# Shifted products on GpSimd and a new order of work in a long-convolution and mixture-of-experts kernel

## The edit

GpSimd makes the shifted products of heads 1 to 31, each at the head of the step before its own, ahead of GpSimd's other work of that step. VectorE keeps those of head 0. Until the tiles start, units rotate through six PSUM banks instead of three, the second-half sums of the head before go behind units 2 and 3 and so behind the own products, the ranks go behind unit 4, unit 5 moves ahead of the turn of the rows, and the slots go behind q's sums. The start is rearranged: one load for taps and skips, all issued by SyncE, the first Toeplitz load ahead of the second head's c, units 0 and 1 of head 0 weighed earlier, and loads of the experts' weights spread over eight steps.

```diff
@@ -209,12 +209,30 @@
 BATCHES = {1: (4, 8)} | {4 * b - 3: (4 * b, 4 * b + 4) for b in range(2, NQ)}
 
 
+
+FREE = NU * opens(0)
+ALL_BANKS = YB + 3
+
+
+def bank_of(no):
+    return no % ALL_BANKS if no < FREE else no % YB
+
+
+def bank_free(no):
+
+    return max([i + 1 for i in range(max(0, no - 2 * ALL_BANKS), no) if bank_of(i) == bank_of(no)], default=0)
+
+
+def tile_bank_free(bank):
+    return max(i + 1 for i in range(FREE) if bank_of(i) == bank)
+
+
 def batch_count(h):
 
-    return 1 if h == 0 else 2 if h < 4 else 2 + h // 4
-
-
-def build(nc, x_t, x_turned, c_t, c_flat, taps, skip, w_r, w_a, w_b, consts, out_t):
+    return h + 1 if h < 2 else 3 if h < 4 else 3 + h // 4
+
+
+def build(nc, x_t, x_turned, c_t, c_flat, taps, w_r, w_a, w_b, consts, out_t):
 
     padded = nc.dram_tensor("padded_taps", [H, PAD], F32, kind="Internal").ap()
     sorted_x = nc.dram_tensor("sorted_rows", [ROWS, L], F32, kind="Internal").ap()
...
@@ -249,7 +266,8 @@
         qs = sb("qs", [P, 2, NB, REC])
         wt = sb("weighted", [P, NB, WREC])
         strips = wt[:, :, 0:W0].rearrange("p n (d c) -> p n d c", d=3)
-        kp = wt[0:H].rearrange("p n c -> p (n c)")[:, 0:PAD]
+        taps_mem = wt[0:H].rearrange("p n c -> p (n c)")
+        kp, skips = taps_mem[:, 0:PAD], taps_mem[:, PAD:PAD + 1]
         x2t = sb("x2_turned", [P, NB, CH])
         junk = qn
         total1, nmean1, dev1, ve1, rstd1, shift1 = (sb(n + "1", [P, H]) for n in ("total", "nmean", "dev", "ve", "rstd", "shift"))
@@ -289,6 +307,7 @@
         y_ps = [bank(f"y{i}") for i in range(YB)]
         t_ps, m_ps = bank("t_ps"), bank("m_ps")
         xg_ps, h_ps, o_ps = bank("xg_ps"), bank("h_ps"), bank("o_ps")
+        unit_ps = [*y_ps, xg_ps, h_ps, o_ps]
 
         s_first, s_const, s_taps, s_padd, s_padw = sem("first_consts"), sem("const_loaded"), sem("taps_loaded"), sem("padded_step"), sem("padded_written")
         s_wr, s_wa, s_wb = sem("router_loaded"), sem("wa_loaded"), sem("wb_loaded")
@@ -415,26 +434,30 @@
                 sp.wait_ge(s_afin, d - DENSE + 1)
                 sp.dma_start(out_t[d], x[:, d, :]).then_inc(s_out, 16)
 
+            sp.dma_start(taps_mem[:, P:PAD + 1], taps).then_inc(s_taps, 16)
             load_x(0)
             sp.dma_start(cst[:, 0:K_UP], consts[:, 0:K_UP]).then_inc(s_first, 16)
             load_c_row(0)
             load_c(0)
+            sp.wait_ge(s_padd, 1)
+            sp.dma_start(padded, kp).then_inc(s_padw, 16)
             load_x(1)
+            sp.wait_ge(s_padw, 16)
+            load_toeplitz(0)
+            load_c_row(1)
             load_c(1)
-            load_c_row(1)
             sp.dma_start(wr[:], w_r.rearrange("(c p) e -> p c e", p=P)).then_inc(s_wr, 16)
             sp.dma_start(cst[:, K_UP:NK], consts[:, K_UP:NK]).then_inc(s_const, 16)
             load_x(2)
-            load_x(3)
-            sp.wait_ge(s_padw, 16)
             load_x_turned(0)
-            for h in range(4, 8):
+            for h in range(3, 8):
                 load_x(h)
 
             def weights(s):
-                n = s - 3
-                if 0 <= n < NB:
+                n, inner = divmod(s - 3, 2)
+                if 0 <= n < NB and inner == 0:
                     sp.dma_start(wa[:, :, n, :], w_a[:, n * P:(n + 1) * P, :].rearrange("e p n -> p e n")).then_inc(s_wa, 16)
+                elif 0 <= n < NB:
                     part = slice(2 * n, 2 * n + 2)
                     sp.dma_start(wb[:, part], w_b[part].rearrange("e p n -> p e n")).then_inc(s_wb, 16)
                 if s == 2:
@@ -528,12 +551,29 @@
                     nc.gpsimd.indirect_dma_start(fetched_to[i][:, k, :], None, outputs_of[win],
                                                  bass.IndirectOffsetOnAxis(out_of[:, k, h:h + 1], 0)).then_inc(s_g[i], 16)
 
+            def products(h):
+                c, p = c_in[:, h % 2], pair[:, h % 2]
+                own = c[:, :, 0:CH]
+                pool.wait_ge(s_c[h % 2], 16 * (h // 2 + 1))
+                if h >= 2:
+                    pool.wait_ge(s_y, NU * (h - 1))
+                pool.wait_ge(s_prod, h)
+                nc.gpsimd.tensor_tensor(p[:, :, 0:D0].rearrange("p n (d c) -> p n d c", d=3), repeated(own), shifted(own, B), ALU.mult)
+                nc.gpsimd.tensor_tensor(p[:, :, D4:REC], c[:, :, 0:CH // 2], c[:, :, CH // 2:CH], ALU.mult).then_inc(s_prod, 1)
+
             nc.gpsimd.memset(minus_half[:], -0.5).then_inc(s_set, 1)
             nc.gpsimd.memset(zeros[:], 0.0).then_inc(s_set, 1)
-            pool.wait_ge(s_set, 2)
+            nc.gpsimd.memset(rstd1[:, 0:1], 1.0).then_inc(s_set, 1)
+            pool.wait_ge(s_set, 3)
+            power(shift1[:, 0:1], rstd1[:, 0:1], s_set)
+            pool.wait_ge(s_set, 4)
             scale1(0, 1, 1)
-            scale1(1, 4, 2)
+            scale1(1, 2, 2)
+            products(1)
+            scale1(2, 4, 3)
             for s in range(END):
+                if 2 <= s + 1 < H:
+                    products(s + 1)
                 if s % 2 and 0 <= (s - 3) // 2 < H // 2:
                     scale2((s - 3) // 2)
                 if s - 1 in BATCHES:
@@ -565,18 +605,20 @@
                 nc.scalar.copy(wt[:, half, W4 + CH // 2:WX], wt[:, half, W4:W4 + CH // 2]).then_inc(s_tail, 1)
 
             def moments1(h, turned):
+
+                off = xn[:, h, :] if h < XR else junk[:]
                 act.wait_ge(s_x[h % 8], 16 * (h // 8 + 1))
-                if turned:
+                if h >= XR:
                     act.wait_ge(s_qT, turned)
                 if count["dev2"]:
                     act.wait_ge(s_dev2, count["dev2"])
                 if h:
                     act.wait_ge(s_dev1, h)
-                nc.scalar.activation(junk[:], x[:, h, :], ACT.Copy, accum_out=total1[:, h:h + 1]).then_inc(s_mo1, 1)
+                nc.scalar.activation(off, x[:, h, :], ACT.Copy, accum_out=total1[:, h:h + 1]).then_inc(s_mo1, 1)
                 act.wait_ge(s_mo1, 2 * h + 1)
                 nc.scalar.mul(nmean1[:, h:h + 1], total1[:, h:h + 1], -1.0 / L).then_inc(s_mo1, 1)
                 act.wait_ge(s_mo1, 2 * h + 2)
-                nc.scalar.activation(junk[:], x[:, h, :], ACT.Square, bias=nmean1[:, h:h + 1], accum_out=dev1[:, h:h + 1])\
+                nc.scalar.activation(off, x[:, h, :], ACT.Square, bias=nmean1[:, h:h + 1], accum_out=dev1[:, h:h + 1])\
                     .then_inc(s_dev1, 1)
                 count["dev1"] = h + 1
 
@@ -687,18 +729,13 @@
                     if b is not None:
                         hidden_out(b)
 
-            act.dma_start(kp[:, P:PAD], taps).then_inc(s_taps, 16)
-            act.dma_start(skips[:], skip).then_inc(s_taps, 16)
-            act.wait_ge(s_padd, 1)
-            act.dma_start(padded, kp).then_inc(s_padw, 16)
             moments1(0, 0)
-            act.wait_ge(s_padw, 16)
-            act.dma_start(toep[:, 0, :], bass.AP(padded.tensor, 1, [[1, P], [1, L]])).then_inc(s_t[0], 16)
             norm_q(0)
             q_out(0)
-            for h in range(1, 4):
-                moments1(h, 1)
+            moments1(1, 1)
             norm_q(1)
+            for h in range(2, 4):
+                moments1(h, 2)
             for s in range(END):
                 if 1 <= s <= H:
                     copy_tails(s - 1, 1)
@@ -771,11 +808,11 @@
                     pe.wait_ge(s_prod, h + 1)
                     pe.wait_ge(s_d0, h + 1)
                 no = NU * h + u
-                if no >= YB:
-                    pe.wait_ge(s_wt, no - YB + 1)
+                if bank_free(no):
+                    pe.wait_ge(s_wt, bank_free(no))
                 lo, hi = UNITS[f]
                 for n in range(r + 1):
-                    product = pe.matmul(y_ps[no % YB][:, 0:hi - lo], toep[:, h % 2, (r - n) * P:(r - n + 1) * P],
+                    product = pe.matmul(unit_ps[bank_of(no)][:, 0:hi - lo], toep[:, h % 2, (r - n) * P:(r - n + 1) * P],
                                         pair[:, h % 2, n, lo:hi], start=(n == 0), stop=(n == r))
                 product.then_inc(s_y, 1)
 
@@ -820,6 +857,8 @@
 
             def turn_rows(t):
                 pe.wait_ge(s_xg[t % TR], 16 * (t // TR + 1))
+                if t == 0:
+                    pe.wait_ge(s_wt, tile_bank_free(YB))
                 if t:
                     pe.wait_ge(s_xe, t)
                 for n in range(NB):
...
@@ -972,7 +1013,8 @@
                     turn_c(s + 1)
                 experts(s, 1)
                 through_all(s, 1)
-                if s % QUAD == 1 and 0 <= (s - 5) // QUAD < NSQ:
+                routed = s % QUAD == 1 and 0 <= (s - 5) // QUAD < NSQ
+                if routed and s >= opens(0):
                     ranks((s - 5) // QUAD)
                 if this:
                     convolve(s, 2)
@@ -983,12 +1025,16 @@
                 through_all(s, 2)
                 if this:
                     convolve(s, 4)
+                if s < opens(0):
+                    if routed:
+                        ranks((s - 5) // QUAD)
```

(51 more changed lines are left out.)

## What the kernel has to compute

```python
x = x + _L0_xattn_ref(ctx_2048, ctx_2048, _layernorm(x, axis=-1), ssm_kernel, D, 8)
x = x + _L0_ffn_ref(_layernorm(x, axis=-1), router_w, Wa, Wb)

def _L0_xattn_ref(k, v, q, ssm_kernel, D, head_dim):      # k = v = ctx, all (16, 256, 512)
    # 32 heads of 8 channels
    kv = jnp.einsum('bhil,bhjl->bijhl', k_, v_)           # products of the channels of a head
    y = ...                                               # causal convolution of kv with ssm_kernel (32, 512), by FFT
    out = y + kv * D[None, None, None, :, None]
    return jnp.einsum('bijhl,bhil->bjhl', out, q_)        # back to (16, 256, 512)

def _L0_ffn_ref(hidden_states, router_w, Wa, Wb):         # 4096 rows of 512, 8 experts of rank 128
    # softmax of normed rows @ router_w, the best two experts, their shares made to sum to 1
    for e in range(N_EXPERTS):
        out = out + combine[:, e, None] * (x @ Wa[e] @ Wb[e])
```

## Baseline

| what | value |
|---|---|
| time, median of 3 runs | 711.07 us (710.93 to 711.49) |
| profiled execution: its time, its span | 711.64 us, 709.8 us |
| TensorE matmuls, busy | 640.9 us, 90% |
| VectorE, busy | 540.5 us, 76% |
| ScalarE, busy | 337.6 us, 48% |
| GpSimd, busy | 178.1 us, 25% |
| chain that ended last | TensorE 60%, VectorE 27%, DMA 6% |

### Profiler output for the unedited kernel

One profiled execution on the slowest core, in us unless ns is written; L12 is line 12 of the kernel. 1 busy time (PEld: TensorE's weight loads), 2 busy tenths in 40 slices (PEclk: granted clock), 3 DMA queues, 4 the chain that ended last, 5 costly groups with the idle time before them and its releaser, 6 DMA issues.

```text
span 709.8 us, 10972 instructions
## 1 busy us (share of the span) xinstructions
PE 640.9 (90%) x3260; PEld 481.7 (68%) x3260; DVE 540.5 (76%) x1078; ACT 337.6 (48%) x877; POOL 178.1 (25%) x184
## 2 busy tenths in 40 slices
PE   3988988888988898789999999999989999999994
PEld 2766766667767677567777778777767766775442
DVE  2799998999999999978888898889887433610147
ACT  4455443444534554255556566455534465564000
POOL 1000053017106303400160006000510077300660
PEclk9999999999999999899999999999999999999998
DMA  8347468226234523764465445444565389984783
GB/s 261 94 133 233 139 187 245 96 84 225 80 96 145 189 91 100 236 185 139 139 239 157 141 137 200 150 141 139 175 219 161 105 300 397 339 288 184 216 285 141
DMA packets 85736, 127.98 MB, mean 180 GB/s; under 512 B 8048, under 2 KB 40432, under 8 KB 85680
## 3 DMA queue, kind: packets, MB, share of 16 engines
q1 hardware_dynamic: 76432, 97.51, 43.2%
q0 software_dynamic: 8960, 29.37, 11.6%
q10 hardware_dynamic: 288, 0.41, 0.3%
HBM read 79.73 MB, written 47.53 MB: 179 GB/s over the span
## 4 chain that ended last, share of the span: by engine, by line
PE 60%; DVE 27%; DMA 6%; issue 5%; SPq 2%; ACT 1%; DVEq 0%; ACTq 0%
PE y L778 25%; PE h_ps L844 8%; PE o_ps L863 7%; DVE weighted L1087 4%; PE y L915 4%; PE y L888 4%; PE xg_ps L826 4%; DVE weighted L1084 4%; DVE pair L1046 2%; DVE qs L1053 2%; PE m_ps L802 2%; DVE weighted L1073 2%; DMA weighted<-in_x_turned_dram 2%; DVE weighted L1089 2%; DVE weighted L1070 2%
## 5 line engine op out<-in xcount | busy, mean ns | idle before, releaser
L778 PE MATMUL y<-pair,toep 128*128 128x320 f32 (+1 forms) x1280 | 345.0, 414 | 18.5 <-DVE weighted L1073 6.8
L778 PEld LDWEIGHTS y<-pair,toep 128*128 128x128 f32 x1280 | 234.1, 193 | 78.4 <-issue 15.8
L487 POOL TENSOR_TENSOR rstd<-ve,minus_half 128x2 f32<-128x2 f32 (+3 forms) x25 | 21.2, 848 | 369.1 <-DVE ve L1009 368.9
L844 PEld LDWEIGHTS h_ps<-wa,xg_turned 128*128 128x128 f32 x560 | 71.1, 193 | 35.3 <-issue 35.3
L1073 DVE TENSOR_TENSOR weighted<-y,qs 128x320 f32<-128x320 f32 x128 | 62.2, 486 | 27.4 <-PE y L778 25.3
L844 PE MATMUL h_ps<-wa,xg_turned 128*128 x560 | 77.1, 281 | 3.4 <-ACT hidden_turned L636 3.1
L512 POOL DMA_INDIRECT sorted_rows<-xn,slot_of x56 | 73.5, 1313 | 23.9 <-issue 14.9
L863 PE MATMUL o_ps<-wb,hidden_turned 128*128 x140 | 73.6, 608 | 0.8 <-ACT hidden_turned L636 0.8
L564 ACT COPY weighted<-weighted 128x288 f32<-128x288 f32 x64 | 28.3, 442 | 91.8 <-DVE weighted L1073 91.8
L1087 DVE TENSOR_TENSOR weighted<-weighted 128x768 f32<-128x768 f32 x64 | 61.3, 958 | 5.9 <-DMA weighted<-in_x_turned_dram 3.7
L1070 DVE TENSOR_TENSOR weighted<-y,qs 128x256 f32<-128x256 f32 x128 | 53.7, 419 | 12.2 <-PE y L778 11.4
(11 more groups left out here) (131 smaller groups left out, 876.5 us busy)
## 6 DMA issues: line engine op xcount, KB each, us to landing
xg<-sorted_rows SPq DMA_DIRECT2D x70, 256.0 KB, 3.6
outputs<-yo SPq DMA_DIRECT2D x70, 256.0 KB, 2.7
c_in<-in_c_t_dram SPq DMA_DIRECT2D x32, 352.0 KB, 4.9
x<-in_x_t_dram SPq DMA_DIRECT2D x32, 256.0 KB, 5.4
weighted<-in_x_turned_dram SPq DMA_DIRECT2D x32, 256.0 KB, 3.3
out_dram<-x SPq DMA_DIRECT2D x32, 256.0 KB, 2.9
toep<-padded_taps SPq DMA_DIRECT2D x31, 256.0 KB, 4.3
sorted_rows<-zeros SPq DMA_DIRECT2D x23, 256.0 KB, 3.9
```

Source lines behind the costliest of these rows:

```text
L778: product = pe.matmul(y_ps[no % YB][:, 0:hi - lo], toep[:, h % 2, (r - n) * P:(r - n + 1) * P], pair[:, h % 2, n, lo:hi], start=(n == 0), ...
L844: product = pe.matmul(h_ps[:, 0:RANK], xgt[:, n * P:(n + 1) * P], wa_flat[:, bass.ds(offsets[t] + n * RANK, RANK)], start=(n == 0), stop=( ...
```

## Forecast, written ahead of the run

VectorE was taken to bound the stage before expert tiles, TensorE the stages with tiles. From 711 us, 34 us came off the heads and 4 off the start, and 3 were added at the first window: 676 us, between 664 and 692.

## Timing with the edit

The kernel now needs 6.8% more time.

The changed kernel takes 759.63 us (median of 4 runs, 759.02 to 761.77) where the kernel before takes 711.28 us in the same comparison: a ratio of 1.068, 95% interval 1.0651 to 1.0708. It is slower by 48 us; 676 us had been forecast.

A forecast was written before the change was run, and what follows sets the result against it.

The forecast's parts named there:

- VectorE sheds 2.17 us a head: Before expert tiles run, the shifted products cost VectorE 1749 + 419 ns a head, which moves to GpSimd.
- the product is hidden on GpSimd: About 10 us of each head are free on GpSimd; products asked for a head later stay hidden well under that.
- a wait of 0.25 us a head for the roots: In odd steps GpSimd makes products before rstd2, for which VectorE's lengths wait; 0.25 us a head of the saving goes.
- a head of the first stage falls from 15.5 to 13.6 us: Before tiles run, VectorE's shed work less a new wait, with TensorE following, saves 1.9 x 18 = 34 us.
- the stage with tiles stays as it is: Later stages, bound by TensorE, were to keep their time; VectorE's shed work is worth something in the first stage alone.
- the start gains 4 us: At the start the Toeplitz load gets ahead of other loads and products leave the chain: about 4 us together.
- opening the first window of tiles loses some 3 us: At the first window, slots and scatter come later in a shorter step, costing some 3 us.
- it would be slower only if a product took GpSimd some 10 us: Slower case, chance 0.05: VectorE waits some 6 us for lengths in nine odd steps, 54 us, giving 727 us.

## Afterwards

### Why the prediction was wrong: VectorE stands while GpSimd reads SBUF

The forecast was 676 us, 35 us less than before, and the kernel became 48 us slower. The main cause: while GpSimd multiplies out of SBUF, which takes 3.45 us for the large product of a head, a VectorE operation with two inputs in SBUF, or a tensor_scalar out of SBUF, does not run; it stands until GpSimd's instruction is done. In the changed kernel all 24 such operations that began within a large product stood, and of 56 operations with an input in PSUM none did. Over the whole trace VectorE stood 73 us, more than the 67 us that it had shed (2.17 us in each of 31 heads): it was busy for 540.5 us before, for 553.9 us after, and for 481.2 us with next to no product work on either engine, 73 us less.

The runs split the 48 us. With the products cut to four elements and everything else as changed the kernel took 690.1 us, 20 us less than before. With memsets of the products' length ahead of those four elements it took 701.9 us: 12 us for lateness and for writing. With the real products, which read SBUF, it took 759.6 us: 58 us more. The three steps add up to the whole by construction (the kernel before took 710.5 us beside the first two runs and 711.3 beside the last, hence 49 against 48), so they split the loss and prove nothing. The evidence is a cross-check that does without the products' data: with the products back on VectorE the kernel took 714.3 us; with GpSimd multiplying constants, for a result that nobody reads, beside that it took 808.9 us (one run); with memsets instead, 728.6 us.

A lower clock of TensorE goes with the 58 us, and the runs do not take it apart from the standing. By the clock records, up to 590 us TensorE spent 96 us at the lower level of 1.2 GHz in the changed kernel, 14 us before, 20 us with the memsets ahead of four elements, and 48 us with the products back on VectorE, where nothing stood. So with the new order the clock is lower even where nothing stands, as long as VectorE has the products; the reason stays open.

The Trainium skill, SBUF — State Buffer, section "Who interferes with whom", states this: VectorE's second pair of SBUF ports is also GpSimd's only one, an operation holds it to its end and the other engine blocks; two inputs in SBUF contend with a GpSimd operation that reads, a two-port mode such as tensor_scalar can take contends with any. The traces agree: beside memsets of 2048 elements none of 83 two-input operations stood, and all 13 tensor_scalar did; and GpSimd's small product of 0.73 us took up to 1.52 us where VectorE had come first.

Point by point:

- *That VectorE sheds 2.17 us a head, and that the product is hidden on GpSimd as long as it stays well under the 10 us free there.* This is the step that failed. The products' 4.2 us a head did fit GpSimd's free time, but free time on one engine was taken for time that costs the other nothing, and VectorE stood 73 us for the 67 that it shed. The one price allowed for, a wait of 0.25 us a head for the roots that GpSimd makes for the row lengths, was the wrong wait: VectorE waited for them once, 0.8 us.
- *That a head of the first stage falls from 15.5 to 13.6 us, 34 us over 18 heads.* Over-sized even where nothing stood. With the products nearly gone heads 0 to 19 came every 14.3 us instead of 15.1, 16 us over 19 heads; TensorE was then busy 94.97 of 100 us in a stretch of that stage, VectorE 85.81. The whole run gained 20 us.
- *That the stage with tiles stays as it is, since TensorE bounds it.* Right of shedding work (19.6 us a head before and with the products nearly gone), wrong of standing, and half of the loss: from head 19 to head 31 the changed kernel needed 28 us more. VectorE had slack there, but stopped for 3 us it still made another engine wait. The chain of the kernel after (start us, us, what) shows one such case:

```profile
451.12 3.39 DVE masks L1197
...
455.66 0.50 DVE weighted L1116
...
456.52 0.29 ACT weighted L605
456.82 0.48 ACT xg_turned L666
457.30 0.18 ACT hidden_turned L678
...
457.71 2.07 PE h_ps L884 x8
...
470.93 0.89 PE h_ps L884 x8
```

  A choice's mask on 32 elements, usually 0.19 us, takes 3.39 us. The weighed unit behind it is late, so ScalarE's tail copies are late, and behind them in ScalarE's queue the hidden rows that TensorE needs; TensorE idles 4.47 us. Then its clock falls, and the eight matmul instructions of a hidden tile take 2.07 us instead of 0.89. The windows of the same stretch:

```profile
450.00:456.00 6.00, 3.24 (x15) 1.91 (x13) 5.69 (x11) 0.00 (x0) 4.14 (x2) 1.00 0.46 152
457.00:467.00 10.00, 9.29 (x33) 8.05 (x34) 4.35 (x11) 3.09 (x7) 1.60 (x4) 0.50 0.16 53
467.00:477.00 10.00, 10.00 (x59) 8.11 (x58) 7.10 (x14) 7.78 (x23) 8.14 (x7) 1.00 0.61 200
```

  The granted clock is 0.50, the lower of its two levels (1.2 of 2.4 GHz), in the 10 us from 457 us on, in which 33 matmul instructions get done; the next 10 us do 59. Four heads take 85 us here, from one such mask to the next, instead of 76. How much of that is the pause and how much the clock was not measured apart. Over the whole kernel the mean clock fell from 0.987 to 0.934, and with the products nearly gone it was 0.984.
- *That the start gains 4 us.* Right: the first weighed unit came at 14.1 us instead of 19.3, and head 3 came at 57.8 against 61.7 us. But in the run with the products on VectorE nothing of it was left by head 19 (311.4 against 306.7 us), so the new order cost what the start brought, at a granted clock of 0.91 between 150 and 250 us where it had been 1.00.
- *That opening the first window of tiles loses some 3 us.* Right where the steps got shorter: with the products nearly gone TensorE waited 5.9 us for the first sorted rows, before the change 2.9. In the changed kernel it was 4.5.
- *That it would be slower only if a product took GpSimd some 10 us and VectorE waited for the lengths.* The products took 4.2 us, and the wait for those roots came once, 0.8 us. The way to the other side was not a wait on a semaphore at all.

### What to carry to other kernels

Before moving elementwise work from VectorE to GpSimd, sort VectorE's operations by where their inputs lie: those with a PSUM input ran beside it here, those with two inputs in SBUF, and tensor_scalar, stood for as long as GpSimd's instruction lasted. Price the move by what VectorE does at that moment, not by GpSimd's idle share, and look for it in the trace as small operations that are far too long, since the profile books the standing as busy time and names no wait. A stop of a few microseconds on an engine with slack still costs when another engine's queue hangs on it, and TensorE's clock may fall with the pause, as it did here from 1.00 to 0.50 for 10 us.

### What the runs showed of the hardware

- A large product of 128 x 1536 elements takes GpSimd 3.45 us, and VectorE 1.75 us.
- A tensor_scalar on two elements a partition, usually 0.16 us, took 3.18 us beside a GpSimd multiplication. Tensor_scalar was also held up behind a GpSimd memset of 1.8 us (13 of 13), while 83 tensor_tensor and scalar_tensor_tensor out of SBUF ran beside such memsets in their usual time, and four tensor_reduce of one SBUF tensor beside a multiplication.
- Work on GpSimd that shares no data with anybody cost 95 us (808.9 in one run against 714.3 us) when it read SBUF, and 14 us (728.6) when it only wrote, with nearly the same busy time (137.4 and 128.4 us).
- GpSimd is held up by VectorE in turn: its product of 128 x 256 elements, usually 0.72 to 0.75 us, took 1.44 to 1.52 us in the five cases in which a VectorE addition of 128 x 768 elements ran at its start, and 2.25 to 2.30 us behind a VectorE addition of 1.75 us (three cases, with the products alone moved).
